# Moving two bias computations and a mask product from DVE to Pool in a fused attention and expert-routing kernel

## The chip, the cores and the metric

One Trainium2 chip, one of its cores. The metric is the device time of one execution in microseconds (us). The engines are called PE (TensorE), DVE (VectorE), ACT (ScalarE), Pool (GpSimd) and SP (SyncE, which here only issues transfers).

## The reference

The input has 32 sequences of 64 tokens with 256 features. A layer of cross attention and a layer of routed experts are added to it, each behind a normalisation without weights:

```python
def _layernorm(x, axis=-1, eps=1e-05):
    m = jnp.mean(x, axis=axis, keepdims=True)
    v = jnp.var(x, axis=axis, keepdims=True)
    return (x - m) / jnp.sqrt(v + eps)
...
x = x + jnp.tanh(g_xattn[0]) * _L0_xattn_ref(_layernorm(x), ctx_2048, ctx_2048)
x = x + jnp.tanh(g_ffn[0]) * _L0_ffn_ref(_layernorm(x), router_weight, gate_up_proj, down_proj)
```

The attention works on 8 heads a sequence, whose scores are 256 by 256 over a depth of 8. The experts:

```python
probs = jax.nn.softmax(x @ router_weight.T)          # 64 experts
top_v, top_i = jax.lax.top_k(probs, 8)
comb = comb.at[jnp.arange(T)[:, None], top_i].add(top_v)
for each expert e:
    gate, up = jnp.split(x @ w_gu[e].T, 2, axis=-1)
    acc = acc + comb[:, e:e+1] * (silu(gate) * up @ w_d[e].T)
```

## The kernel before, in words

The 2048 tokens lie in 16 tiles of 128 rows. Each engine has its own instruction stream, written out by hand in the order in which it runs; semaphores tie the streams together, and no scheduler moves anything. `need(engine, semaphore, value)` makes the engine's queue wait, and all that is written behind it waits too.

The attention loop is a software pipeline over the tiles. `turn(T)` on each engine does, for several tiles at once, one stage each; an offset `d` picks the tile `T.b + d`. In a turn, DVE does the row maxima of tile b's first scores (`take_max`, eight reductions `MX<-SC`, L804), the statistics of the first normalisation of tile b+3 (`ln1_stats`), the update of X by the attention of tile b-3 (`residual`, L820) and its statistics (`ln2`), the routing of tile b-4 (`largest`, `route_rest`, `route_end`) and the places of its rows for tile b-5 (`positions`, `indices_of`). PE computes first scores (`SC<-KP,QC`, L1440), second scores (`ST<-QC,KP`, L1460), the weighted sums (`OX<-PE_T,V`, L1477) and small transposes; ACT the exponentials (L1249) and the two normalisations (`XN<-X,RS`, L1195 and L1210). SP moves keys and queries through memory and back, a tile ahead.

A normalisation is one ACT instruction, x times scale plus bias. The scale is the variance to the power of -1/2, which Pool computes (`deviation`, L653, `RS<-MV,NHALF`, 128x1); the bias is minus the mean times this scale, which DVE computes (`bias`, L779, `RS<-MV,RS`, 128x1). DVE's bias waits for Pool's power by `rstd1` or `rstd2`, and ACT's normalisation waits for the bias by `bias1` or `bias2`.

Routing leaves the probabilities `PR`, the bf16 mask of the eight largest `MASK`, and their product `PRM` (L881), which is read only in the expert stage, when DVE picks the weights (`order_weight`, L894). `keep` on Pool (L674, `GOES`) puts the tile's list of row destinations aside once `ranked` says that it is written.

Pool also sends the rows. `dispatch` issues eight indirect transfers a tile (L685, `x_rows<-XN,IDX`), some tied to the progress of PE's second scores, and `fills` fills the row buffer in memory with zeros in the earlier turns. In a turn Pool's order is: the power for tile b+2, the low part of a key (`key_low`, L660), the power for tile b-3, fill, dispatches of tile b-5, keep. After the 16 turns the stages of the last tiles are written out by hand: `end(...)` on Pool, and on DVE a list of `attended`, `route_rest`, `route_end`, `scaled` (the bias), `placed`.

The expert stage starts when all rows have been sent: SP waits for `dispatched` and loads the rows of 64 experts in turn, PE multiplies, and the weighted results are added up tile by tile at the end.

Of the kernel before, what the change touches and what calls it, by code (L numbers as in the profile page):

```python
# [114 lines left out]
def build(nc, x, keys, vals, g_attn, g_ffn, rwt, wexp, out, debug=None):  # L115
    with ExitStack() as ctx:
# [161 lines left out]
        bias1 = sem("bias1")  # L278
# [24 lines left out]
        bias2 = sem("bias2")  # L303
# [307 lines left out]
        def _(pool):  # L611
# [158 lines left out]
        def _(dve):  # L770
# [92 lines left out]
            def route_rest(T):  # L863

                s = T.slot(-4)
                need(dve, rexp, T.count(-4, 1, 1))
                nc.vector.reciprocal(RSE[:, s], SE[:, s]).then_inc(route, 1)
                need(dve, route, T.count(-4, 8, 2))
                nc.vector.tensor_scalar(PR[:, s], EX[:, s], RSE[:, s], None, ALU.mult).then_inc(route, 1)
                hold(dve, DVE_H, route, T.count(-4, 8, 3))  # L870
                nc.vector.max(TOP[:, s], PR[:, s]).then_inc(route, 1)
                hold(dve, DVE_H, route, T.count(-4, 8, 4))
                nc.vector.match_replace(REST[:, s], TOP[:, s], PR[:, s], -1.0).then_inc(route, 1)

            def route_end(T):

                s = T.slot(-4)
                need(dve, route, T.count(-4, 8, 5))
                nc.vector.tensor_scalar(MASK[:, s], REST[:, s], 0.0, None, ALU.is_lt).then_inc(route, 1)
                need(dve, route, T.count(-4, 8, 6))  # L880
                nc.vector.tensor_tensor(PRM[:, T.b - 4], PR[:, s], MASK[:, s], ALU.mult).then_inc(route, 1)  # L881
                nc.vector.tensor_tensor(SEEN[:, T.slot(-3)], SEEN[:, s], MASK[:, s], ALU.add).then_inc(route, 1)
                if T.has(-4 - XS):
                    need(dve, kept, T.count(-4 - XS, 1, 1))
# [20 lines left out]
            for n in range(2):  # L905
                bias(Turn(0), n, MV1, RS1, rstd1, bias1)
# [26 lines left out]
            def scaled(t):  # L933
                bias(Turn(t + 3), -3, MV2, RS2, rstd2, bias2)

            def turn(T):
                if T.has(0):
                    take_max(T, 0)
                if T.has(2):
                    bias(T, 2, MV1, RS1, rstd1, bias1)  # L940
# [8 lines left out]
                if T.has(-3):  # L949
                    bias(T, -3, MV2, RS2, rstd2, bias2)  # L950
# [39 lines left out]
            scaled(t + 1)  # L990
# [7 lines left out]
            scaled(t + 2)  # L998
# [5 lines left out]
            scaled(t + 3)  # L1004
# [114 lines left out]
            dve.wait_ge(kept, TILES)  # L1119
            dve.wait_ge(route, 8 * TILES)  # L1120
# [57 lines left out]
        def _(act):  # L1178
# [11 lines left out]
            def normalise1(T, d):  # L1190
# [3 lines left out]
                need(act, bias1, T.count(d, 1, 1))  # L1194
# [10 lines left out]
            def normalise2(T):  # L1205
# [3 lines left out]
                need(act, bias2, T.count(-3, 1, 1))  # L1209
# [3 lines left out]
            def put_max(T, d, h):  # L1213
# [4 lines left out]
                if h and T.has(-4):  # L1218
                    need(act, route, T.count(-4, 8, 1))
# [207 lines left out]
        def _(pe):  # L1427
# [219 lines left out]
            pe.wait_ge(route, 8 * TILES)  # L1647
# [141 lines left out]
```

## Time and the profile before

| | |
|---|---|
| median of 3 runs | 660.96 us (657.65 to 661.4) |
| the profiled execution's own time | 659.62 us |
| its span, first to last instruction | 657.9 us |
| mean granted TensorE clock | 0.923 of 2.4 GHz |
| DVE busy | 501.9 us, 76% of the span |
| PE busy | 514.6 us, 78% |
| ACT busy | 435.1 us, 66% |
| Pool busy | 353.8 us, 54% |

The span is that of one execution; its own time of 659.62 us holds some 1.7 us around the span. Busy shares are means over stages that differ: the attention loop runs up to about 297 us, the last tiles' stages to about 349 us, the experts behind that.

### The profile page before, as it was taken

The page shows a single profiled execution, that of the slowest core. Times are in us where ns is not written, and L with a number is a line of the kernel's source. Part 1 is how long each engine was busy: PE and PEld are TensorE (multiplying, and loading weights), DVE is VectorE, ACT ScalarE, POOL GpSimd, SP SyncE. Part 2 cuts the span into 40 slices and gives each one's busy share as a digit, 9 for nine tenths or more (in the row PEclk, how much of TensorE's full clock was granted, in tenths as well). Part 3 has the DMA queues.
Part 4 walks back from the last instruction along what each step waited for, and adds up shares of the span by engine and source line. Part 5 has one row for each costly group of instructions (what it writes and reads, how often), then busy time and mean ns, then how long its engine had stood idle before and what let it go on. Part 6 is the DMA issues. An engine that isn't in the chain of part 4 may idle for free.

```text
span 657.9 us, 14643 instructions
## 1 busy us (share of the span) xinstructions
PE 514.6 (78%) x4084; PEld 410.7 (62%) x4084; DVE 501.9 (76%) x1389; ACT 435.1 (66%) x911; POOL 353.8 (54%) x393
## 2 busy tenths in 40 slices
PE   0389879999999999987303999899998999991555
PEld 0265546566666665655102998899988989981443
DVE  3658758999989998875473778889887878870777
ACT  4558758777767777767300888789887887878000
POOL 8511112666666564567771377667777667774000
PEclk9999989999989998978655999999999999996678
DMA  6888877878877787932334698899988898943996
GB/s 140 160 243 201 225 162 189 227 220 219 225 215 217 197 192 181 261 140 100 108 116 128 186 291 264 285 276 281 276 278 278 257 281 265 289 143 127 416 422 242
DMA packets 75649, 146.74 MB, mean 223 GB/s; under 512 B 14104, under 2 KB 50986, under 8 KB 73552
## 3 DMA queue, kind: packets, MB, share of 16 engines
q1 hardware_dynamic: 56816, 97.71, 52.6%
q0 software_dynamic: 16176, 45.27, 20.9%
q10 hardware_dynamic: 2608, 3.15, 2.1%
q8 instruction: 25, 0.41, 0.3%
q14 instruction: 24, 0.20, 0.1%
HBM read 90.34 MB, written 59.92 MB: 228 GB/s over the span
## 4 chain that ended last, share of the span: by engine, by line
SPq 23%; DVE 20%; PE 18%; issue 14%; DMA 11%; POOL 10%; ACT 4%; POOLq 0%; DVEq 0%; ACTq 0%
SPq L546 8%; DVE MX L804 8%; POOL x_rows L685 8%; PE ST L1460 6%; SPq L550 5%; PE OX L1477 5%; SPq L535 4%; DVE OT L1149 3%; DMA out_dram<-OT 3%; SPq L497 3%; PE SC L1440 2%; ACT PE_T L1249 2%; DMA X<-x_rows 2%; DMA y_rows<-PE_T,IDX 2%; DMA KP<-k_scr 1%
## 5 line engine op out<-in xcount | busy, mean ns | idle before, releaser
L1249 ACT ACTIVATE PE_T<-ST 128x512 f32<-128x512 f32 x256 | 139.1, 597 | 69.5 <-PE ST L1460 68.9
L804 DVE TENSOR_REDUCE MX<-SC 128x4 f32<-128x1024 f32 x128 | 154.6, 1215 | 35.6 <-PE SC L1440 35.0
L740 POOL DMA_INDIRECT y_rows<-PE_T,IDXE x128 | 135.1, 1055 | 72.5 <-issue 33.5
L685 POOL DMA_INDIRECT x_rows<-XN,IDX x128 | 125.6, 981 | 64.3 <-issue 30.4
L1684 PE MATMUL SC<-XTP,WP 128*128 128x320 f32 x768 | 124.6, 311 | 0.0
L1684 PEld LDWEIGHTS SC<-XTP,WP 128*128 128x128 f32 x768 | 114.6, 190 | 0.0
L1460 PE MATMUL ST<-QC,KP 128*128 128x256 f32 x512 | 108.5, 329 | 6.9 <-ACT PE_T L1249 5.3
L1460 PEld LDWEIGHTS ST<-QC,KP 128*128 128x128 f32 x512 | 76.0, 200 | 47.0 <-ACT PE_T L1249 28.8
L1440 PE MATMUL SC<-KP,QC 32*128 32x256 f32 x512 | 59.6, 333 | 45.0 <-DMA QC<-q_scr 20.7
L1440 PEld LDWEIGHTS SC<-KP,QC 32*128 32x128 f32 x512 | 39.2, 198 | 61.3 <-issue 29.2
L1332 ACT CAST XTP<-ST 128x768 fp32r<-128x768 f32 x64 | 44.3, 693 | 45.1 <-PE ST L1672 41.9
L1477 PE MATMUL OX<-PE_T,V 128*32 128x256 f32 x1024 | 73.4, 407 | 0.0
L1053 DVE TENSOR_TENSOR XTP<-ST,XTP 128x768 fp32r<-128x768 f32 x64 | 52.6, 822 | 26.8 <-ACT XTP L1332 26.2
L1670 PE MATMUL ST<-IDENT,XE 128*128 128x128 f32 x256 | 44.1, 282 | 33.1 <-DMA XE<-x_rows 19.3
L1059 DVE TENSOR_TENSOR WP<-W,WP 128x768 fp32r<-128x768 f32 x64 | 61.0, 955 | 2.7 <-ACT WP L1339 1.6
L1696 PE MATMUL ST<-WP,HP 128*128 128x256 f32 x384 | 61.0, 294 | 2.3 <-ACT PE_T L1364 2.3
L1670 PEld LDWEIGHTS ST<-IDENT,XE 128*128 128x128 f32 x256 | 31.7, 143 | 40.5 <-DMA XE<-x_rows 20.4
L1339 ACT CAST WP<-W 128x768 fp32r<-128x768 f32 x64 | 53.2, 833 | 0.0
L1696 PEld LDWEIGHTS ST<-WP,HP 128*128 128x128 f32 x384 | 49.6, 189 | 3.9 <-DVE HP L1080 1.7
L1741 PE MATMUL SC<-ACC,DIAG 128*128 128x256 f32 x80 | 25.7, 492 | 31.7 <-DMA ACC<-y_rows 26.1
L1741 PEld LDWEIGHTS SC<-ACC,DIAG 128*128 128x128 f32 x80 | 19.9, 255 | 37.4 <-issue 33.4
L653 POOL TENSOR_TENSOR RS<-MV,NHALF 128x1 f32<-128x1 f32 x32 | 18.2, 569 | 46.4 <-DVE MV L792 28.9
(156 smaller groups left out, 812.6 us busy)
## 6 DMA issues: line engine op xcount, KB each, us to landing
W<-experts_dram SPq DMA_DIRECT2D x64, 384.0 KB
XE<-x_rows SPq DMA_DIRECT2D x128, 144.0 KB
ACC<-y_rows SPq DMA_DIRECT2D x16, 1024.0 KB, 10.0
x_rows<-FILL POOLq DMA_DIRECT2D x16, 576.0 KB
QC<-q_scr SPq DMA_DIRECT2D x56, 128.0 KB, 5.2
X<-x_rows SPq DMA_DIRECT2D x64, 72.0 KB
k_scr<-KS SPq DMA_DIRECT2D x16, 256.0 KB
q_scr<-QS SPq DMA_DIRECT2D x16, 256.0 KB, 2.8
```

The lines of the kernel that those rows point to most:

```text
L685: pool.indirect_dma_start(x_rows, bass.IndirectOffsetOnAxis(ap=IDX[:, rows, k:k + 1], axis=0), XN2[:, rows, :], None).then_inc(dispatched[ ...
L740: pool.indirect_dma_start(y_rows, bass.IndirectOffsetOnAxis(ap=IDXE[:, n % YS, j:j + 1], axis=0), Y[:, n % YS, j, :], None, bounds_check=T ...
L804: nc.vector.tensor_reduce(MX[:, u // 4].rearrange("p r (j g) -> p j r g", j=2)[:, :, :, group(u) % 4], SC[:, u % 2, :, :].rearrange("p j ( ...
L1059: nc.vector.tensor_tensor(WP[:, w, 1], W[:, n % SLOTS, :], WP[:, w, 0].bitcast(F32), ALU.subtract).then_inc(w_low, 1)
L1249: nc.scalar.activation(PE_T[:, h % EXP_RING, :], ST[:, j, :], ACT.Exp, scale=SCALE).then_inc(exp_done, 1)
L1339: nc.scalar.copy(WP[:, w, 0], W[:, n % SLOTS, :]).then_inc(w_high, 1)
L1440: mm = nc.tensor.matmul(SC[:, u % 2, j, r * D:(r + 1) * D], QC[rows, s0, group(u), r * P:(r + 1) * P], KP[rows, s0, head(u, j), :], start= ...
L1460: mm = nc.tensor.matmul(ST[:, j, r * D:(r + 1) * D], KP[:, s1, head(u, j), r * P:(r + 1) * P], QC[:, s1, group(u), :], start=True, stop=True)
L1477: mm = nc.tensor.matmul(OX[32 * g:32 * g + 32, p * D:(p + 1) * D], V[:, s, r, at:at + 32], PE_T[:, h % EXP_RING, r * D:(r + 1) * D], start ...
L1670: mm = nc.tensor.transpose(XP[:, k, j * P:(j + 1) * P], XE[:, s, j, k * P:(k + 1) * P], IDENT[:, :])
L1684: mm = nc.tensor.matmul(GU[:, b, c, :], WP[:, n % WS, wa, k * 2 * I + c * I:k * 2 * I + (c + 1) * I], XTP[:, n // 2 % 2, xa, k, own(n)], s ...
L1696: mm = nc.tensor.matmul(YP[j][0:ROWS_J[j]], HP[:, b, ha, chunk(n, j)], WP[:, n % WS, wa, 4 * I:], start=(at == 0), stop=(at == len(PRODUCT ...
```

## The change

`deviation` on Pool gets a second instruction, the bias, behind the power. It waits for the power by the semaphore that the power raises, `rstd1` or `rstd2`, which now count two a tile. `bias` on DVE goes, with its calls in the turns (for tile b+2, between max 0 and the update of X; for tile b-3, between max 2 and `largest`) and the three calls of `scaled` in the last tiles. ACT's normalisations wait for `rstd1` and `rstd2`. The product `PRM` leaves `route_end` on DVE and becomes a second instruction of `keep` on Pool, so `kept` counts two a tile and `route` seven instead of eight. Since `PR` has three slots, DVE now waits in `route_rest` for the product of the tile three before.

```diff
@@ Pool
                 nc.gpsimd.tensor_tensor(rs[:, s, 0:1], mv[:, s, 1:2], NHALF[:, :], ALU.pow).then_inc(done, 1)
+                need(pool, done, T.count(d, 2, 1))
+                nc.gpsimd.tensor_scalar(rs[:, s, 1:2], mv[:, s, 0:1], rs[:, s, 0:1], -1.0, ALU.mult, ALU.mult).then_inc(done, 1)
...
                     nc.gpsimd.tensor_copy(GOES[:, T.b - 5], XN2[:, T.row_slot(-5), DEST:ROW].bitcast(U16)).then_inc(kept, 1)
+                    nc.gpsimd.tensor_tensor(PRM[:, T.b - 5], PR[:, T.slot(-5)], MASK[:, T.slot(-5)], ALU.mult).then_inc(kept, 1)
@@ DVE
-            def bias(T, d, mv, rs, ready, done):
-                s = T.slot(d)
-                need(dve, ready, T.count(d, 1, 1))
-                nc.vector.tensor_scalar(rs[:, s, 1:2], mv[:, s, 0:1], rs[:, s, 0:1], -1.0, ALU.mult, ALU.mult
-                                        ).then_inc(done, 1)
...
-                need(dve, route, T.count(-4, 8, 2))
+                need(dve, route, T.count(-4, 7, 2))
+                if T.has(-4 - PW):
+                    need(dve, kept, T.count(-4 - PW, 2, 2))
                 nc.vector.tensor_scalar(PR[:, s], EX[:, s], RSE[:, s], None, ALU.mult).then_inc(route, 1)
...
-                nc.vector.tensor_tensor(PRM[:, T.b - 4], PR[:, s], MASK[:, s], ALU.mult).then_inc(route, 1)
...
-                if T.has(2):
-                    bias(T, 2, MV1, RS1, rstd1, bias1)
                 if T.has(-3):
                     residual(T)
...
-                if T.has(-3):
-                    bias(T, -3, MV2, RS2, rstd2, bias2)
                 if T.has(-4):
                     largest(T)
...
-            scaled(t + 1)
...
-            scaled(t + 2)
...
-            scaled(t + 3)
@@ ACT
-                need(act, bias1, T.count(d, 1, 1))
+                need(act, rstd1, T.count(d, 2, 2))
...
-                need(act, bias2, T.count(-3, 1, 1))
+                need(act, rstd2, T.count(-3, 2, 2))
```

DVE's instructions at the start of an ordinary turn, before the change. `QS` is the low part of the queries, which ends the turn before; `MX` are max 0, max 1 and max 2; `RS` is the bias, `X` the update, `ST` and `MV` its statistics.

```order
L799 TENSOR_TENSOR QS<-XN,QS 128x256 [waits norm1,q_out0]
L804 TENSOR_REDUCE MX<-SC 128x2x2 [waits scored]
L779 TENSOR_SCALAR RS<-MV,RS 128x1 [waits rstd1]
L820 SCALAR_TENSOR_TENSOR X<-ST,TG,X 128x256 [waits misc_c]
L823 BN_STATS ST<-X 128x6 [waits att]
L804 TENSOR_REDUCE MX<-SC 128x2x2 [waits scored]
L828 BN_AGGR MV<-ST 128x2 [waits att]
L830 TENSOR_SCALAR MV<-MV 128x1 [waits att]
L804 TENSOR_REDUCE MX<-SC 128x2x2 [waits scored]
L779 TENSOR_SCALAR RS<-MV,RS 128x1 [waits rstd2]
```

The same place on DVE after the change.

```order
L794 TENSOR_TENSOR QS<-XN,QS 128x256 [waits norm1,q_out0]
L799 TENSOR_REDUCE MX<-SC 128x2x2 [waits scored]
L815 SCALAR_TENSOR_TENSOR X<-ST,TG,X 128x256 [waits misc_c]
L818 BN_STATS ST<-X 128x6 [waits att]
L799 TENSOR_REDUCE MX<-SC 128x2x2 [waits scored]
L823 BN_AGGR MV<-ST 128x2 [waits att]
L825 TENSOR_SCALAR MV<-MV 128x1 [waits att]
L799 TENSOR_REDUCE MX<-SC 128x2x2 [waits scored]
L847 TENSOR_REDUCE NM<-ST 128x1 [waits misc_a]
```

Both biases are gone, and with them DVE's waits for `rstd1` and `rstd2`.

Pool's instructions in the last tiles' stages before the change, from the third dispatch of tile 12 to the second of tile 14; the power is that of tile 15.

```order
L685 DMA x_rows<-XN,IDX 139392x288 x6
L674 COPY GOES<-XN 128x64 [waits ranked]
L685 DMA x_rows<-XN,IDX 139392x288 [waits place,ranked]
L685 DMA x_rows<-XN,IDX 139392x288 x3
L653 TENSOR_TENSOR RS<-MV,NHALF 128x1 [waits att]
L685 DMA x_rows<-XN,IDX 139392x288 x4
L674 COPY GOES<-XN 128x64 [waits ranked]
L685 DMA x_rows<-XN,IDX 139392x288 [waits ranked,place]
```

The same place on Pool after the change.

```order
L686 DMA x_rows<-XN,IDX 139392x288 x6
L674 COPY GOES<-XN 128x64 [waits ranked]
L675 TENSOR_TENSOR PRM<-PR,MASK 128x64
L686 DMA x_rows<-XN,IDX 139392x288 [waits place,ranked]
L686 DMA x_rows<-XN,IDX 139392x288 x3
L651 TENSOR_TENSOR RS<-MV,NHALF 128x1 [waits att]
L653 TENSOR_SCALAR RS<-MV,RS 128x1 [waits rstd2]
L686 DMA x_rows<-XN,IDX 139392x288 x4
L674 COPY GOES<-XN 128x64 [waits ranked]
L675 TENSOR_TENSOR PRM<-PR,MASK 128x64
L686 DMA x_rows<-XN,IDX 139392x288 [waits ranked,place]
```

A product now stands behind each copy and a bias behind each power, ahead of the next dispatches.

## Rows read from the trace of the kernel before

**Rows 1.** Page, part 4: shares of the chain that ended last, by engine

```profile
SPq 23%; DVE 20%; PE 18%; issue 14%; DMA 11%; POOL 10%; ACT 4%; POOLq 0%; DVEq 0%; ACTq 0%
```

**Rows 2.** Chain of waits, turns 7 and 8: start, duration, engine, output, line

```profile
150.65 1.14 DVE MX L804
...
156.29 1.05 POOL x_rows L685
...
157.35 0.25 POOL GOES L674
157.59 0.54 POOL RS L653
```

**Rows 3.** Timeline of DVE, turn 8: start, duration, instruction, idle time before

```profile
158.16 0.21 DVE L779 TENSOR_SCALAR RS<-MV,RS 128x1 f32<-128x1 f32 x1 [0.34 <-POOL RS L653]
...
161.67 0.21 DVE L779 TENSOR_SCALAR RS<-MV,RS 128x1 f32<-128x1 f32 x1
161.79 0.22 DVE L852 TENSOR_REDUCE NM<-ST 128x1 f32<-128x64 f32 x1
```

**Rows 4.** Line L779: idle time of its engine before it, and times

```profile
  POOL RS L653: 6.0, 9
```

**Rows 5.** Timeline of PE, turns 7 to 9

```profile
153.94 0.81 PE L1460 MATMUL ST<-QC,KP 128*128 128x256 f32 x4
...
156.05 0.74 PE L1440 MATMUL SC<-KP,QC 32*128 32x256 f32 x8
...
160.40 0.50 PE L1440 MATMUL SC<-KP,QC 32*128 32x256 f32 x4 [0.18 <-DVE MX L804]
...
172.77 0.74 PE L1440 MATMUL SC<-KP,QC 32*128 32x256 f32 x8
```

**Rows 6.** Timeline of PE, turns 5 and 6

```profile
106.19 0.74 PE L1440 MATMUL SC<-KP,QC 32*128 32x256 f32 x8
...
109.86 0.75 PE L1440 MATMUL SC<-KP,QC 32*128 32x256 f32 x8
...
120.56 0.74 PE L1460 MATMUL ST<-QC,KP 128*128 128x256 f32 x4
...
122.61 0.74 PE L1440 MATMUL SC<-KP,QC 32*128 32x256 f32 x8
```

**Rows 7.** Timeline of PE, turns 14 and 15

```profile
259.27 0.74 PE L1440 MATMUL SC<-KP,QC 32*128 32x256 f32 x8
...
275.67 0.74 PE L1440 MATMUL SC<-KP,QC 32*128 32x256 f32 x8
```

**Rows 8.** Timeline of Pool, the last tiles' stages

```profile
297.42 0.57 POOL L653 TENSOR_TENSOR RS<-MV,NHALF 128x1 f32<-128x1 f32 x1 [1.46 <-DVE MV L830]
...
337.92 1.51 POOL L685 DMA_INDIRECT x_rows<-XN,IDX  x1 [0.16 <-issue]
339.74 0.97 POOL L685 DMA_INDIRECT x_rows<-XN,IDX  x1 [0.30 <-issue]
```

**Rows 9.** Chain of waits behind the last dispatch

```profile
347.36 2.46 DMA x_rows<-XN,IDX
...
350.25 0.59 SPq L550
```

**Rows 10.** Chain of waits, between turns 3 and 4

```profile
85.04 3.39 issue
```

**Rows 11.** Timeline of Pool, turn 8

```profile
158.84 0.73 POOL L660 TENSOR_TENSOR KS<-KR,KS 128x256 fp32r<-128x256 f32 x1 [0.71 <-ACT KS L1188]
```

**Rows 12.** Groups of instructions on Pool: busy us, mean ns | idle before

```profile
L637 POOL TENSOR_SCALAR_AFFINE_SELECT SELC<-SELC 128x8 f32<-128x8 f32 x1 | 0.2, 193 | 0.1
```

**Rows 13.** Single lines: count, duration in ns, least/median/most, first and last start

```profile
L660 POOL TENSOR_TENSOR KS<-KR,KS x16: 712/725/728, 5.8 to 243.9; 128x256 fp32r<-128x256 f32 x16
L799 DVE TENSOR_TENSOR QS<-XN,QS x16: 416/420/426, 7.9 to 257.8; 128x256 fp32r<-128x256 f32 x16
L881 DVE TENSOR_TENSOR PRM<-PR,MASK x16: 224/224/226, 101.4 to 327.6; 128x64 f32<-128x64 f32 x16
```

More of the change, by code:

```diff
@@ L867, in route_rest @@
                 nc.vector.reciprocal(RSE[:, s], SE[:, s]).then_inc(route, 1)
-                need(dve, route, T.count(-4, 8, 2))
+                need(dve, route, T.count(-4, 7, 2))
+                if T.has(-4 - PW):
+                    need(dve, kept, T.count(-4 - PW, 2, 2))
                 nc.vector.tensor_scalar(PR[:, s], EX[:, s], RSE[:, s], None, ALU.mult).then_inc(route, 1)
-                hold(dve, DVE_H, route, T.count(-4, 8, 3))
+                hold(dve, DVE_H, route, T.count(-4, 7, 3))
                 nc.vector.max(TOP[:, s], PR[:, s]).then_inc(route, 1)
-                hold(dve, DVE_H, route, T.count(-4, 8, 4))
+                hold(dve, DVE_H, route, T.count(-4, 7, 4))
                 nc.vector.match_replace(REST[:, s], TOP[:, s], PR[:, s], -1.0).then_inc(route, 1)
@@ L877, in route_end @@
                 s = T.slot(-4)
-                need(dve, route, T.count(-4, 8, 5))
+                need(dve, route, T.count(-4, 7, 5))
                 nc.vector.tensor_scalar(MASK[:, s], REST[:, s], 0.0, None, ALU.is_lt).then_inc(route, 1)
-                need(dve, route, T.count(-4, 8, 6))
-                nc.vector.tensor_tensor(PRM[:, T.b - 4], PR[:, s], MASK[:, s], ALU.mult).then_inc(route, 1)
+                need(dve, route, T.count(-4, 7, 6))
                 nc.vector.tensor_tensor(SEEN[:, T.slot(-3)], SEEN[:, s], MASK[:, s], ALU.add).then_inc(route, 1)
                 if T.has(-4 - XS):
-                    need(dve, kept, T.count(-4 - XS, 1, 1))
+                    need(dve, kept, T.count(-4 - XS, 2, 1))
                 nc.vector.tensor_tensor_scan(XN2[:, T.row_slot(-4), DEST:ROW].bitcast(U16), ONES[:, 0:E], MASK[:, s],
@@ L904, in _ @@
                 ln1_stats(Turn(0), n)
-            for n in range(2):
-                bias(Turn(0), n, MV1, RS1, rstd1, bias1)
             ln1_stats(Turn(0), 2)
@@ L931, in attended @@
                 ln2(Turn(t + 3))
-            def scaled(t):
-                bias(Turn(t + 3), -3, MV2, RS2, rstd2, bias2)
             def turn(T):
@@ L1065, in _ @@
                 if at % K8 == 0:
-                    dve.wait_ge(kept, at // K8 + 1)
-                    dve.wait_ge(route, 8 * (at // K8) + 7)
+                    dve.wait_ge(kept, 2 * (at // K8) + 2)
                 order_weight(at // K8, at)
@@ L1118, in _ @@
                 expert_step(0, n)
-            dve.wait_ge(kept, TILES)
-            dve.wait_ge(route, 8 * TILES)
+            dve.wait_ge(kept, 2 * TILES)
             with dve.Fori(1, E // SLOTS - 1) as i:
@@ L1218, in put_max @@
                 if h and T.has(-4):
-                    need(act, route, T.count(-4, 8, 1))
+                    need(act, route, T.count(-4, 7, 1))
                 if h and T.has(-5):
@@ L1232, in shares @@
                 s = T.slot(-4)
-                need(act, route, T.count(-4, 8, 1))
+                need(act, route, T.count(-4, 7, 1))
                 if T.has(-5) and T.b < TILES:
@@ L1503, in before_it @@
                 s, to = T.slot(-5), pos_ps(T.b - 5)
-                need(pe, route, T.count(-5, 8, 8))
+                need(pe, route, T.count(-5, 7, 7))
                 nc.tensor.matmul(to, UPPER[:, :], MASK[:, s], start=True, stop=False)
@@ L1646, in _ @@
             pe.wait_ge(dve_const, 8)
-            pe.wait_ge(route, 8 * TILES)
+            pe.wait_ge(route, 7 * TILES)
             pe.wait_ge(place, 4 * TILES)
```

2 lines of the change are left out of this document (removed).

## The prediction

> A turn below is one pass of the attention loop, numbered by the tile whose first scores it computes; "scores 0" is the pair of first-score groups that opens a turn on PE, "max 0" to "max 7" are the eight DVE reductions of a turn. Times are in us.
>
> **What bounds the kernel now.** I read the chain of waits first. DVE and PE hold some 20% each of the span, SP's queue 23%, most of that in the expert stage, which the edit does not touch [rows 1]. The edit acts in the attention loop (to about 297) and in the last tiles' stages (to about 349). In an ordinary turn the chain [rows 2] goes from DVE's max 5 over PE's scores and sums to two row dispatches on Pool, Pool's copy, Pool's power, and only then to DVE's bias. So DVE waits for Pool: its timeline shows it idle 0.34 before the first bias [rows 3]. Ahead of this line DVE sat idle for Pool 9 times, 6.0 in all, among them once at the start and once, the longest, in the last tiles [rows 4].
>
> What would be late next? The trace has turns that answer it. Scores 0 of turns 8 and 9 start at 156.05 and 172.77, a period of 16.72 [rows 5]. Turn 5 has the same work on PE, ACT and DVE, but Pool has no rows to dispatch before it, so its power is early: 106.19 to 122.61, period 16.42 [rows 6]. There the second pair of score groups runs as one block at 109.86; in turn 8 it is cut in two, the second half waiting 0.18 for a late max 1. Turn 14 has neither the first bias nor the first normalisation, and still takes 259.27 to 275.67, 16.40 [rows 7]. So without the wait for Pool a turn is bound by a loop through two engines: max 2 to max 5 on DVE, then from max 5 to the next turn's second pair on PE, which max 2 awaits. The first bias lies outside that loop.
>
> After the loop Pool is the bound. From its power at 297.42 to the last dispatch at 347.36 it runs with no gap but one of some 0.30 before each of 38 dispatches [rows 8, 9], and the chain goes on from the last dispatch's landing to SP's loads of expert rows [rows 9].
>
> **The change, part by part.** The first normalisation's bias leaves DVE, with its wait of 0.34. Max 1 comes early enough, PE's second pair runs as one block, and max 2 waits for it as in turn 5. Worth 16.72 - 16.42 = 0.30 a turn in turns 6 to 13, eight (in turn 12 the wait had just been met; I count it as the others).
>
> The second normalisation's bias lies between max 2 and max 3, inside the loop. The instruction behind it starts 0.12 later [rows 3]: worth 0.12 a turn, in turns 5 to 15. ACT reads this bias only behind three more pairs of its own work; Pool's later delivery is hidden by that.
>
> The masked probabilities lie behind max 5, where DVE has only to be back for max 0, and max 0 waits for PE's scores 0. Removing them gives 0 in the loop; without this cover it would be their 0.22 a turn [rows 13].
>
> The loop: 8 x 0.42 + 3 x 0.12 = 3.7 less. ACT is close behind: in turn 8 it stretched PE's last second scores from 0.74, as in turn 5, to 0.81 [rows 5, 6]. At 16.30 it has a little slack left by turn 5's pattern, so I leave the sum. Turns 0 to 4 give nothing: their chain runs on transfers, PE and ACT, and the 3.39 before turn 4 takes up what turn 3 gains [rows 10]. At the start the low part of the first keys comes 0.3 later on Pool and the low part of the first queries earlier on DVE; both feed the same chain of transfers: 0, within 0.3.
>
> In a turn Pool gets the multiplication and one bias ahead of the low part of a key, which now sits idle 0.71 for ACT [rows 11], and one bias ahead of a dispatch that waits longer than that for DVE. I cost these at 0. Without that cover they would be 0.6 and 0.3 on Pool, with the key's write and the second normalisation behind them. DVE's new wait, for the masked probabilities of three tiles before, is met more than a turn ahead; in the last tiles too Pool has put tile 12's aside well before DVE asks: 0.
>
> In the last tiles nothing covers Pool. Behind 297.42 stand three biases and four multiplications (the fifth follows the last dispatch). Neither is on Pool before. **Bias**: below, a select of 128x8, 0.19, with its wait fully hidden; above, the power, 0.57, with the 0.10 that Pool idled before a select which waits for its own semaphore [rows 8, 12]. I take the select and that wait, 0.30, since DVE's bias too takes 0.21, a select's time, and the power's length is its arithmetic. **Multiplication**: below, the copy of 64 columns with one input, 0.25 [rows 2]; above, the key subtraction of 256 columns with two inputs, 0.72 [rows 13]. A fixed part like the select's and the rest by columns gives 0.19 + (0.72 - 0.19) / 4 = 0.33, which I take. Sum: 3 x 0.30 + 4 x 0.33 = 2.2 more, with ends at 3 x 0.19 + 4 x 0.25 = 1.6 and 3 x 0.67 + 4 x 0.72 = 4.9. DVE's longest wait for Pool goes, but Pool's next dispatch indices were ready microseconds ahead: 0.
>
> The trace prices such a move: the same 256-column subtraction takes 0.42 on DVE and 0.72 on Pool, 1.7 times [rows 13]. The Trainium skill, "GPSIMD Engine Reference", section "Performance versus the Vector engine", advises against this direction, with 1.96 times for a two-input operation; by its factor the four multiplications would come to 1.5 instead of 1.3, and the result 0.2 later.
>
> Net: -3.7 + 2.2 = -1.5. The profiled execution took 659.62, of which 657.9 is the span; it would become 658.1. The median of the runs shown is 660.96, 1.3 above it; the result will be a median too, so I state 660.96 - 1.5 = **659.5**.
>
> **Rivals.**
> (a) DVE alone bounds the loop, and all that is taken from it counts: 0.34 + 0.21 at the first bias, 0.12, 0.22, so 0.89 in 8 turns and 0.34 in 3, 8.1 less; with the tail, net -5.9: 655.1. For it: DVE has hardly another idle moment in turns 6 to 9. Against: turns 5 and 14, where it has them, and waits for PE.
> (b) Slower: Pool's price in the last tiles. If both operations cost their upper ends, 4.9, the net is +1.2: 662.2. It decides the sign from 3.7, that is 0.53 for each of the seven. For it: the power's 0.57 on one column. Against: the select's 0.19.
> (c) Another train sets the loop's pace once the wait is gone (transfers of keys and queries, as before turn 4, or ACT) and it gives nothing back: +2.2, 663.2. Against: turn 5 ran at 16.42 with the same transfers and the same ACT work.
> (d) Pool and DVE exclude each other at SBUF. One row may show it: a dispatch took 1.51, not 0.97, while DVE ran the long subtractions of the weights [rows 8]. Two new operations caught so are 2 x 0.54 = 1.1: 660.6. Against: Pool's key subtraction, beside all kinds of DVE work, lies within 0.712 and 0.728 in 16 cases [rows 13]. The Trainium skill, "SBUF — State Buffer", section "Who interferes with whom", states that a VectorE instruction with two SBUF inputs and a GpSimd instruction that reads SBUF shut each other out for the whole instruction; this is (d)'s mechanism.
>
> **How the numbers follow.** Forecast 0.60, (a) 0.10, (b) 0.13, (c) 0.10, (d) 0.07. That the code does not do what it says is excluded by the instruction lists. The runs shown differ by 3.7 among themselves. Range: from (a), 655.1, to just above (c), 663.5. A measurement of this kernel can tell about 1%, 6.6, from no change: faster than 654.3 needs (a) and a cheap tail, 0.06; slower than 667.6 needs (b) and (c) together and more, 0.04; within, 0.90.
>
> **What the profile of the changed kernel would show.** DVE's idle time ahead of the update of X gone; scores 0 to scores 0 at 16.3 in turns 6 to 8; max 2 waiting for PE; Pool's power of tile 13 some 3.7 earlier; from there to the last dispatch 52.1 instead of 49.9; Pool's bias near 0.2, its multiplication near 0.33. I am wrong if the turn stays above 16.5, or if a new Pool operation takes over 0.5.

## The result and the profile after

The changed kernel takes 665.21 us (median of 16 runs, 662.75 to 668.96), the kernel before 660.81 (16 runs alongside). The ratio is 1.0079, 95% interval 1.0054 to 1.0104: slower by 0.8%, some 5 us, where 1.5 us less was forecast. Ratios here are estimated from the single executions, without those over 1.5% above the fastest of their kernel, so they are not the quotients of the medians, which is 1.0067 here. The profiled execution took 667.46 us, its span is 665.6, its mean granted TensorE clock 0.913 instead of 0.923. Times below are in us.

I look first at the wait that was to go. DVE's timeline at the start of turn 8, after the change: start, duration, instruction, idle time before.

```profile
159.77 1.23 DVE L799 TENSOR_REDUCE MX<-SC 128x4 f32<-128x1024 f32 x1 [0.35 <-PE SC L1422]
160.92 0.47 DVE L815 SCALAR_TENSOR_TENSOR X<-ST,TG,X 128x256 f32<-128x256 f32 x1
161.42 0.43 DVE L818 BATCH_NORM_STATS2 ST<-X 128x6 f32<-128x256 f32 x1
161.77 1.21 DVE L799 TENSOR_REDUCE MX<-SC 128x4 f32<-128x1024 f32 x1
```

It is gone: the update of X stands right behind max 0, where DVE sat idle 0.34 and then computed the bias [rows 3]. Now the period of the turns, by PE's scores 0, as in [rows 5].

```profile
125.11 0.74 PE L1422 MATMUL SC<-KP,QC 32*128 32x256 f32 x8
...
142.95 0.73 PE L1422 MATMUL SC<-KP,QC 32*128 32x256 f32 x8
...
159.23 0.74 PE L1422 MATMUL SC<-KP,QC 32*128 32x256 f32 x8
...
177.07 0.74 PE L1422 MATMUL SC<-KP,QC 32*128 32x256 f32 x8
```

Turn 7 takes 16.28, and so do 5, 9, 11 and 13: the forecast was 16.30. But turns 6 and 8 take 17.84, and so do 10, 12 and 14. The stretches of turns 5 to 8, cut some 2 us ahead of the scores 0, each line with its length, the busy time of PE, its weight loads, DVE, ACT and Pool, then TensorE's granted clock, the DMA share and GB/s:

```profile
106.90:123.20 16.30, 15.07 (x147) 9.98 (x146) 14.24 (x35) 13.09 (x28) 7.96 (x11) 1.00 0.74 185
123.20:141.00 17.80, 16.70 (x148) 10.93 (x148) 16.29 (x39) 13.14 (x28) 11.78 (x17) 0.90 0.86 244
141.00:157.30 16.30, 15.05 (x147) 9.93 (x146) 14.12 (x35) 13.09 (x28) 11.17 (x16) 1.00 0.82 215
157.30:175.20 17.90, 16.81 (x148) 10.96 (x148) 16.15 (x38) 13.24 (x28) 11.65 (x17) 0.90 0.82 223
```

The same view of the kernel before, turns 6 to 9:

```profile
123.15:139.87 16.72, 15.36 (x150) 10.18 (x146) 15.61 (x39) 13.16 (x26) 10.62 (x14) 1.00 0.81 224
139.87:156.59 16.72, 15.35 (x150) 10.19 (x146) 15.60 (x39) 13.17 (x26) 10.60 (x14) 1.00 0.81 223
156.59:173.32 16.73, 15.36 (x150) 10.19 (x146) 15.62 (x39) 13.17 (x26) 10.61 (x14) 1.00 0.84 222
173.32:191.53 18.21, 16.92 (x150) 10.96 (x146) 15.53 (x40) 13.10 (x26) 10.59 (x14) 0.91 0.78 211
```

The long turns are those in which the clock fell. Before, that was turns 9 and 13 of the ten from 5 to 14; after, every second one. Within turn 6 of the changed kernel, microsecond by microsecond, PE alone:

```profile
132.00:133.00 1.00, 0.39 (x6) 1.00 1.00 264
133.00:134.00 1.00, 1.00 (x8) 0.90 0.98 221
134.00:135.00 1.00, 1.00 (x6) 0.50 1.00 282
...
136.00:137.00 1.00, 1.00 (x13) 0.50 1.13 226
137.00:138.00 1.00, 1.00 (x8) 0.89 1.12 216
```

PE waits for max 3 (0.61, in the line with busy 0.39), and a microsecond later its clock is 1.2 GHz instead of 2.4, for (0.10 + 3 x 0.50 + 0.11) / 0.50 = 3.4. That wait by itself is not enough: turn 7 has the same one, and its clock stays whole.

```profile
150.57 0.50 PE L1422 MATMUL SC<-KP,QC 32*128 32x256 f32 x4 [0.59 <-DVE MX L799]
```

In turn 6 matmuls and exponentials behind the fall come late, and the turn is 1.56 longer than its neighbour. Ten turns from 5 to 14 took 169.5 before (max 0 at 106.73 to 276.22) and 170.6 after (109.36 to 279.96). Without a drop they would take some 163 after and 166.5 before: the shortening is there, and the longer turns with a fallen clock take it back.

Pool in the last tiles, as in [rows 8]: the power of tile 13, an ordinary product, that of tile 14, and the last dispatch.

```profile
299.63 0.59 POOL L651 TENSOR_TENSOR RS<-MV,NHALF 128x1 f32<-128x1 f32 x1
300.32 0.26 POOL L653 TENSOR_SCALAR RS<-MV,RS 128x1 f32<-128x1 f32 x1
300.74 1.04 POOL L686 DMA_INDIRECT x_rows<-XN,IDX  x1 [0.16 <-issue]
...
308.13 0.25 POOL L674 COPY GOES<-XN 128x64 uint16<-128x64 uint16 x1
308.34 0.31 POOL L675 TENSOR_TENSOR PRM<-PR,MASK 128x64 f32<-128x64 f32 x1
308.82 1.02 POOL L686 DMA_INDIRECT x_rows<-XN,IDX  x1 [0.17 <-issue]
...
341.86 0.26 POOL L674 COPY GOES<-XN 128x64 uint16<-128x64 uint16 x1
342.06 1.03 POOL L675 TENSOR_TENSOR PRM<-PR,MASK 128x64 f32<-128x64 f32 x1
343.26 1.56 POOL L686 DMA_INDIRECT x_rows<-XN,IDX  x1 [0.16 <-issue]
...
352.80 0.97 POOL L686 DMA_INDIRECT x_rows<-XN,IDX  x1 [0.30 <-issue]
```

The same places before:

```profile
298.18 1.02 POOL L685 DMA_INDIRECT x_rows<-XN,IDX  x1 [0.20 <-issue]
...
305.54 0.25 POOL L674 COPY GOES<-XN 128x64 uint16<-128x64 uint16 x1
305.95 0.97 POOL L685 DMA_INDIRECT x_rows<-XN,IDX  x1 [0.16 <-issue]
...
337.52 0.24 POOL L674 COPY GOES<-XN 128x64 uint16<-128x64 uint16 x1
```

That stretch was 49.94 [rows 8, 9] and is 53.17: 3.2 more, not 2.2. From power to dispatch it is 1.11 instead of 0.76, and some 0.35 more for the other two powers as well. From copy to dispatch it is 0.69 instead of 0.41 with an ordinary product, and 1.40 instead of 0.40 in tile 14. All multiplications together:

```profile
L675 POOL TENSOR_TENSOR PRM<-PR,MASK x16: 304/314/1033, 126.6 to 354.0; 128x64 f32<-128x64 f32 x16
```

Fifteen of the sixteen took about 0.31; that of tile 14 took 1.03. It ran beside DVE's long subtraction of the weights:

```profile
341.91 2.00 DVE L1043 TENSOR_TENSOR WP<-W,WP 128x768 fp32r<-128x768 f32 x2 [1.21 <-issue]
```

So the tail adds 3 x 0.35 for biases, 3 x 0.28 for ordinary multiplications and 1.0 for that of tile 14, 2.9 in all; the rest is dispatches that run a little longer.

### The profile page after: what moved, and what is told of

The parts are those of the page before. It is cut to its first block, busy times and chain, and to the rows that moved or that the text cites. A ratio compares the mean times of both kernels' runs of the same rounds, so it can differ in the third digit from the quotient of the medians.

```text
span 665.6 us, 14654 instructions
## 1 busy us (share of the span) xinstructions
PE 517.3 (78%) x4084; PEld 412.1 (62%) x4084; DVE 496.5 (75%) x1341; ACT 434.4 (65%) x911; POOL 370.1 (56%) x441
## 4 chain that ended last, share of the span: by engine, by line
PE 33%; DMA 15%; DVE 15%; issue 11%; SPq 11%; ACT 8%; POOL 5%; POOLq 0%; DVEq 0%; ACTq 0%
PE ST L1442 9%; PE OX L1459 8%; DVE MX L799 6%; DMA y_rows<-PE_T,IDX 5%; PE SC L1666 4%; PE SC L1422 4%; ACT PE_T L1231 4%; SPq L544 4%; POOL x_rows L686 4%; DMA out_dram<-OT 3%; DVE OT L1131 3%; SPq L548 2%; DMA X<-x_rows 2%; PE ST L1678 2%; SPq L533 2%
## 5 line engine op out<-in xcount | busy, mean ns | idle before, releaser
L741 POOL DMA_INDIRECT y_rows<-PE_T,IDXE x128 | 137.1, 1071 | 72.5 <-issue 32.9
L1442 PE MATMUL ST<-QC,KP 128*128 128x256 f32 x512 | 110.1, 331 | 8.7 <-ACT PE_T L1231 7.4
L1422 PE MATMUL SC<-KP,QC 32*128 32x256 f32 x512 | 56.3, 328 | 44.2 <-DMA KP<-k_scr 26.6
L1459 PE MATMUL OX<-PE_T,V 128*32 128x256 f32 x1024 | 75.0, 414 | 0.0
L1459 PEld LDWEIGHTS OX<-PE_T,V 128*32 128x32 f32 x1024 | 28.1, 114 | 23.1 <-issue 6.9
L1346 ACT COPY PE_T<-ST 128x256 f32<-128x256 f32 x128 | 41.0, 372 | 1.5 <-PE OX L1678 1.5
```

Source lines behind the costliest of these rows:

```text
L741: pool.indirect_dma_start(y_rows, bass.IndirectOffsetOnAxis(ap=IDXE[:, n % YS, j:j + 1], axis=0), Y[:, n % YS, j, :], None, bounds_check=T ...
L1422: mm = nc.tensor.matmul(SC[:, u % 2, j, r * D:(r + 1) * D], QC[rows, s0, group(u), r * P:(r + 1) * P], KP[rows, s0, head(u, j), :], start= ...
L1442: mm = nc.tensor.matmul(ST[:, j, r * D:(r + 1) * D], KP[:, s1, head(u, j), r * P:(r + 1) * P], QC[:, s1, group(u), :], start=True, stop=True)
L1459: mm = nc.tensor.matmul(OX[32 * g:32 * g + 32, p * D:(p + 1) * D], V[:, s, r, at:at + 32], PE_T[:, h % EXP_RING, r * D:(r + 1) * D], start ...
```

## The experiments

The theory: **(A)** what the loop gains by shorter turns, the granted clock takes back, since PE's clock falls more often when the turn is shorter; what is left is Pool's price in the last tiles. Rivals: the loop gains nothing because work went to Pool; the start costs the difference; chance. All kernels below ran five rounds against the kernel before, 12 runs each (9 for the last; 29 to 35 of the kernel before). "Clock" is the mean over all executions and the whole span, its standard error 0.0005 to 0.0023; "drops" counts the turns 5 to 14 with a fallen clock in the one profiled execution.

| kernel | median | before | ratio, 95% interval | clock | turn without drop | drops |
|---|---|---|---|---|---|---|
| before | | 660.88 to 661.74 | | 0.921 to 0.923 | 16.72 | 2 |
| after2 (changed, again) | 665.43 | 660.88 | 1.0062, 1.0032 to 1.0091 | 0.9156 | 16.29 | 5 |
| part_start | 662.31 | 660.88 | 1.0016, 0.9989 to 1.0042 | 0.9224 | 16.73 | 2 |
| part_loop | 660.88 | 660.88 | 0.9979, 0.9947 to 1.0011 | 0.9157 | 16.29 | 5 |
| part_tail | 664.29 | 660.88 | 1.0054, 1.0027 to 1.0081 | 0.9225 | 16.74 | 3 |
| tail_no14 | 663.46 | 661.74 | 1.0032, 1.0005 to 1.0058 | 0.9198 | 16.74 | 3 |
| tail_three | 660.65 | 661.74 | 0.9987, 0.9957 to 1.0017 | 0.9230 | 16.75 | 2 |
| wait_moved | 660.37 | 660.88 | 0.9993, 0.9970 to 1.0016 | 0.9168 | 16.40 | 4 |
| loop_slow2 | 660.11 | 661.52 | 0.9988, 0.9963 to 1.0013 | 0.9168 | 16.29 | 5 |
| loop_slow3 | 662.60 | 660.88 | 1.0022, 0.9994 to 1.0051 | 0.9189 | 16.50 | 3 |
| loop_warm | 656.49 | 661.74 | 0.9914, 0.9883 to 0.9945 | 0.9234 | 16.28 | 4 |
| loop_warm_both | 654.12 | 661.52 | 0.9890, 0.9857 to 0.9924 | 0.9278 | 16.28 | 1 |
| before_warm | 659.46 | 661.52 | 0.9973, 0.9941 to 1.0006 | 0.9254 | 16.73 | 2 |
| after_warm | 664.27 | 661.52 | 1.0035, 1.0003 to 1.0068 | 0.9171 | 16.28 | 4 |
| after_warm_both | 661.63 | 660.88 | 1.0022, 0.9991 to 1.0053 | 0.9201 | 16.28 | 2 |
| best_b | 654.84 | 660.88 | 0.9906, 0.9876 to 0.9935 | 0.9274 | 16.29 | 0 |

### The change again, and its three parts

after2 is the changed kernel. The parts are the kernel before with sets of tiles whose biases and products Pool makes (B1, B2 for the two normalisations, PP for the products), each with semaphores of its own:

```diff
+B1 = set(range(3))                                               # part_start
+B1, B2, PP = set(range(3, 16)), set(range(13)), set(range(11))    # part_loop
+B2, PP = set(range(13, 16)), set(range(11, 16))                   # part_tail
...
+                if T.tile(d) in (B1 if rs is RS1 else B2):
+                    need(pool, done, T.count(d, 1, 1))
+                    nc.gpsimd.tensor_scalar(rs[:, s, 1:2], mv[:, s, 0:1], rs[:, s, 0:1], -1.0, ALU.mult, ALU.mult)
...
+                    if T.b - 5 in PP:
+                        nc.gpsimd.tensor_tensor(PRM[:, T.b - 5], PR[:, T.slot(-5)], MASK[:, T.slot(-5)], ALU.mult)
```

> The changed kernel once more, for a second profile of it. If the clock of TensorE is the cause in the loop, its granted clock falls again in the middle of every second turn from turn 6 on, five times or so up to turn 14, with turns of 16.3 and 17.8 us in turns. If what the first profile shows is chance of one execution, the drops lie elsewhere and are about three, as before. The time should be 1.005 to 1.010 of before by either.

> Only the first three tiles' first biases on Pool, all else as before. If the start carries part of the loss (the first profile has the first scores of turn 0's second half 1.5 us later), the time is 1.2 to 1.8 us longer and the first keys' low parts come 0.3 and 0.7 us later on Pool. If that 1.5 us was chance among the transfers, the time is that of before, within 0.7 us.

> Only the turns: the first biases of tiles 3 to 15, the second biases of tiles 0 to 12 and the products of tiles 0 to 10 on Pool; start and last tiles as before. My forecast's step says 3.7 us less. The theory of the clock says that an undisturbed turn shrinks to 16.3 us but TensorE's clock falls in more turns, at 1.6 us each, so that the time is between 1 us less and 1.5 us more. The rival, that only the start and the last tiles cost, keeps the 3.7 us less.

> Only the last tiles: the second biases of tiles 13 to 15 and the products of tiles 11 to 15 on Pool; all else as before. My forecast's step says 2.2 us more. From the first profile of the change I now expect 2.8 to 3.4 us more: a bias of 0.26 us with a gap of 0.10 us before it, a product of 0.31 us, and one product of 1.03 us where DVE runs the long subtractions of the weights. If the last tiles hid it, it would be 0.

The changed kernel repeats: 1.0062, with the same turns. Part by part, in us of the kernel before: the loop -1.4 (-3.5 to 0.7), the last tiles 3.6 (1.8 to 5.4), the start 1.1 (-0.7 to 2.8); together 3.3, where the whole change gives 4.1. The last tiles agree with the 2.8 to 3.4 expected. The loop, -1.4 by the ratio and 0 by the medians, lies at theory A's range of 1 less to 1.5 more and short of the forecast's 3.7 less. The start is not decided by the times. The loop's part has the short turns and the low clock, the other two neither. Two stretches of part_loop, turns 7 and 8 (columns as above):

```profile
139.14:157.00 17.86, 16.77 (x150) 10.83 (x146) 15.14 (x36) 13.11 (x26) 11.40 (x17) 0.90 0.77 214
157.00:173.28 16.28, 15.04 (x150) 10.10 (x146) 15.03 (x36) 13.20 (x26) 11.52 (x17) 1.00 0.85 223
```

The mean clocks say the same over all executions: at 0.9227 a span of 659 holds 2 x 0.0773 x 659 = 102 us at 1.2 GHz, at 0.9157 it holds 111. The 9 more are 2.7 drops of 3.4 each. If all lay in the turns, 2.7 x 1.57 = 4.2 is what the 3.7 of the shortening was spent on; this is an estimate from above. Between the two profiled executions, with clocks of 0.923 and 0.912, the same sum gives some 15 more at 1.2 GHz, and the three more drops in turns 5 to 14 are 10 of them. The profiled execution of part_loop was also the slowest of its twelve.

### The last tiles

tail_no14 is part_tail with the product of tile 14 left on DVE; tail_three is the kernel before with one more dispatch ahead of the power of tile 13:

```diff
-PP = set(range(11, 16))
+PP = {11, 12, 13, 15}
```

```diff
-            end(TILES - 5, 2, TILES - 3)
+            end(TILES - 5, 3, TILES - 3)
```

> The part of the change in the last tiles alone (part_tail), but the masked probabilities of tile 14 stay on VectorE. In part_tail and in the changed kernel GpSimd's product of tile 14 ran beside VectorE's weight subtraction of 2 x 768 columns and took 1.03 us, where the others took 0.31. Theory A (the two engines hold each other up over SBUF, and that is the 1 us by which the last tiles cost more than forecast): from the power of tile 13 to the last dispatch 53.27 falls by 1.0 to 1.2 to about 52.2 us. Theory B (the subtraction's effect falls on whatever GpSimd does then): a dispatch beside it grows instead, from 1.0 to 1.5 or more, and the stretch falls by 0.3 to 0.7 only. The time falls from 664.3 by as much, to 663.1 (A) or 663.8 (B).

> The kernel before with one number changed: in the first of the stages behind the loop GpSimd issues three dispatches of tile 11, not two, ahead of the power of tile 13. Before, GpSimd stood idle for 1.46 us there and waited for VectorE's deviation. Theory A (GpSimd bounds the last tiles from that power on): the third dispatch (1.26 us with its gap) fits into that idle time, the last dispatch comes 1.2 to 1.3 us earlier, and the time falls by as much, to 659.6 us. Theory B (another train bounds the last tiles, so GpSimd's additions there were not what cost the change 3.3 us): the last dispatch stays, 660.9 us, with idle time elsewhere on GpSimd.

From the power to the last dispatch tail_no14 takes 298.88 to 350.82, 51.94, which is 1.33 less than part_tail's 53.27, a little more than theory A's 1.0 to 1.2. The dispatches beside the weight subtraction (DVE, 341.43 to 343.3):

```profile
341.04 0.24 POOL L696 COPY GOES<-XN 128x64 uint16<-128x64 uint16 x1
341.44 0.98 POOL L709 DMA_INDIRECT x_rows<-XN,IDX  x1 [0.16 <-issue]
342.73 1.41 POOL L709 DMA_INDIRECT x_rows<-XN,IDX  x1 [0.30 <-issue]
```

A dispatch still grows to 1.41, but the 1.03 is gone: theory A's size, with B's long dispatch, which the kernel before has too (1.51 [rows 8]). In the median, 663.46 and 664.29 cannot be told apart. In tail_three the power starts at 299.71 with 0.56 idle before it, and the last dispatch at 348.35: 48.64, 1.30 less than before's 49.94, as forecast. So Pool does bound these stages. In the median, 0.9987, a gain of that size cannot be told from none.

### Does the shorter turn lower the clock, or the moved work?

wait_moved leaves all work on DVE and only puts the first bias later; loop_slow2 and loop_slow3 are part_loop with a statistics instruction done twice, at the turn's end and behind max 0:

```diff
                 if T.has(0):
                     take_max(T, 0)
-                if T.has(2):
-                    bias(T, 2, MV1, RS1, rstd1, bias1)
...
                 if T.has(-3):
                     ln2(T)
+                if T.has(2):
+                    bias(T, 2, MV1, RS1, rstd1, bias1)
```

```diff
+                if T.b:
+                    need(dve, again, T.b - 1)
+                    nc.vector.bn_stats(ST_AGAIN[:, :], X[:, at, :]).then_inc(again, 1)
                 nc.vector.bn_stats(ST1[:, s], X[:, at, :]).then_inc(ln1, 1)
```

```diff
                     take_max(T, 0)
+                if T.b and T.has(2):
+                    need(dve, again, T.b - 1)
+                    nc.vector.bn_stats(ST_AGAIN[:, :], x_at(T, 2)).then_inc(again, 1)
```

> The kernel before, and of the first bias only its place is changed: VectorE computes it not behind the maxima of unit 0 (where it waited 0.34 us for GpSimd's power in each turn) but ahead of the maxima of unit 2. No work moves to GpSimd and none leaves VectorE. Theory A (the shorter turn by itself makes the clock fall more often): undisturbed turns of 16.28 to 16.4 us as in the loop's part of the change, mean clock down from 0.9225 to 0.916, the time within 1.5 us of the kernel before, 660 to 662 us. Theory B (the clock fell for what the change put on GpSimd or took off VectorE): turns of 16.3, the clock at 0.9225, the time 3 to 6 us below the kernel before, 655 to 658 us.

> This is the loop's part of the change alone (part_loop), and VectorE computes the row statistics of the tile after the next ones twice in the turns 1 to 12, the second time into a scratch tile: 0.47 us more of VectorE's work per turn by the rows of that instruction (0.43 us and its gap), which makes the undisturbed turn as long as in the kernel before, 16.7 to 16.8 us. Theory A (the clock falls the more often the shorter the turn, so the shortening is worth nothing and its loss costs nothing): mean granted clock over the executions back from 0.916 to 0.921 to 0.923, the time within 1.5 us of part_loop, 659 to 662 us. Theory B (the drops do not depend on the turn's length, but on where the moved work stands): clock stays at 0.916 and the time rises by 12 times 0.47, to 666 us.

> The loop's part of the change, and VectorE computes the statistics of a tile a second time (0.47 us, into a scratch tile) right behind the maxima of unit 0, where the kernel before waited for GpSimd. Where they were added at the turn's end they fell in a wait for scores and left the turn at 16.29 us. Theory A (turn length): turns of 16.5 to 16.75 us, drops in 2 to 4 of the turns 5 to 14, mean clock back to 0.921 to 0.923, the time within 1.5 us of part_loop, 659 to 662 us. Theory B (the clock follows where the work stands, not the length): clock 0.916, 13 times 0.3 to 0.47 on the time, 664.5 to 667 us.

wait_moved, turns 7 and 8:

```profile
137.62:155.46 17.84, 16.63 (x150) 10.85 (x146) 15.54 (x39) 13.11 (x26) 10.59 (x14) 0.90 0.78 214
155.46:171.86 16.40, 14.89 (x150) 10.08 (x146) 15.57 (x39) 13.19 (x26) 10.68 (x14) 1.00 0.79 221
```

This is theory A at its plainest, since no work has to move for it. Nothing went to Pool, the turn went from 16.72 to 16.40, and the clock from 0.921 to 0.9168, with drops in every second turn, and the time is the kernel before's, not the 655 to 658 of the rival. loop_slow2 missed its aim: the second statistics fell in DVE's wait for scores 0. In part_loop, at the start of turn 9, that wait is 0.36:

```profile
173.28 1.23 DVE L830 TENSOR_REDUCE MX<-SC 128x4 f32<-128x1024 f32 x1 [0.36 <-PE SC L1471]
```

In loop_slow2, at the end of turn 7, both statistics run and no wait is left before max 0:

```profile
154.53 0.41 DVE L818 BATCH_NORM_STATS2 ST_AGAIN<-X 128x6 f32<-128x256 f32 x1
154.87 0.40 DVE L819 BATCH_NORM_STATS2 ST<-X 128x6 f32<-128x256 f32 x1
...
157.62 1.23 DVE L835 TENSOR_REDUCE MX<-SC 128x4 f32<-128x1024 f32 x1
```

The turn stayed at 16.29 and the clock at 0.9168, so it cannot tell the two theories apart; it shows that 0.4 of DVE's work there is free. loop_slow3 made the turn 16.50, with 3 drops and a clock of 0.9189, half way back; its median, 662.6, lies just above theory A's range and below B's, so this run does not decide.

These kernels do not separate the turn's length from PE's waits in it. In a turn without a drop PE stands idle (the turn's length less PE's busy time) for 1.36 before, 1.25 in part_loop, 1.51 in wait_moved and 1.06 in loop_slow3, so the sum does not order them by their drops. The longest single wait does so for the first three, with 0.54, 0.60 and 0.73, but in loop_slow3 it is 0.42, and the clock is not above the kernel before's (0.9189 against 0.9211, standard errors 0.0012 and 0.0008). Shown is that the turns shortened here, with or without Pool, come with more drops; why they do stays open.

### Filling TensorE's waits

PE issues the four matmuls of the first scores twice, in unit 4 alone or in units 4 and 6; the second time they write the same values to the same place.

```diff
-                    for r in range(MT):
+                    for r in [r for r in range(MT)] * (2 if u in (4, 6) else 1):
                         for j in range(2):
```

loop_warm (4) and loop_warm_both (4, 6) are part_loop with it, after_warm (4) and after_warm_both (4, 6) the changed kernel, before_warm (4, 6) the kernel before.

> This is the loop's part of the change alone (part_loop), and TensorE issues the four matmuls of the scores of unit 4 twice in each turn, over the same PSUM values: 0.37 us of work that falls in the 0.6 us in which it waits for the maxima of unit 3. Theory A (the clock gives the shortening back, and it falls because TensorE stands idle in each turn): the idle time before the scores of unit 5 goes from about 0.6 to 0.2 us, the turn stays at 16.28 us, and the drops of the clock, now in every second turn at 1.57 us each, become rarer: 0 to 3 in turns 5 to 14 instead of 5, so 3 to 8 us less than part_loop over those turns, 653 to 658 us. Theory B (the drops have nothing to do with that idle time, but come with the transfers or the time since the last one): drops in every second turn as before, 660.9 us. Theory C (TensorE sets the pace and the added matmuls lie on the path): turns of 16.65 us, 666 us.

> This is the loop's part of the change alone, and TensorE issues the four matmuls of the scores twice in unit 4 and in unit 6, ahead of both waits for maxima that an undisturbed turn has (0.59 and 0.56 us in part_loop, 0.36 and 0.57 us where unit 4 alone was doubled). Theory A (idle time of TensorE is what the clock falls for): idle time ahead of the two goes to 0.36 and 0.2 to 0.3 us, the mean clock rises over the 0.923 of the kernel with unit 4 doubled, to 0.927 or more, and the time falls below its 656.5 by 1 to 3 us. Theory B (there the gain came from something else): clock 0.923 and 656.5 us, or more, since the added matmuls of unit 6 lie on the path in a turn with a drop (0.37 us in each of some 4): 658 us.

> The kernel before, with the four matmuls of the scores issued twice in units 4 and 6 of each turn, ahead of its two waits of 0.5 us. Nothing of the change is in it. Theory A (idle time of TensorE alone makes the clock fall, and the shortened turn is worth its 0.44 us each when the clock is held): mean clock from 0.9227 to 0.926 or more, undisturbed turns still 16.72 us, time 1 to 3 us below the kernel before, 658 to 660 us, but 3 us or more above the loop's part with the same matmuls added. Theory B (the loop's part is worth nothing by itself and the added matmuls do it all): as fast as the loop's part with them, 656 us.

> The changed kernel, whole, with the four matmuls of the scores of unit 4 issued twice in each turn. Theory A (the changed kernel is slower by what its last tiles cost, 3.3 us, and by a gain of the loop that the clock takes back): mean clock from 0.916 to 0.922 or 0.923, the time from 665.3 down by 4 us to 661.3, so that it is no longer slower than the kernel before. Theory B (the gain of loop_warm is chance or comes only without the part in the last tiles): 665.3 us.

> The changed kernel, whole, with the four matmuls of the scores issued twice in units 4 and 6. With unit 4 alone the clock stayed at 0.917 and 1.5 us were gained; in the loop's part alone units 4 and 6 brought it from 0.916 to 0.928 and gained 5 us. Theory A (the loop is the same in both, so the clock answers in the same way): clock 0.924 to 0.928, the time 665.3 less 5, 659 to 661 us. Theory B (the part in the last tiles or the start sets the phase at which the clock locks to the turns, and unit 6 does not help here): clock 0.917, 664 us.

Useless work on PE makes the kernel faster: 0.9914 and 0.9890, while the turn without a drop stays at 16.28. Transfers, DVE and ACT do the same work in these kernels, so the clock answers to what PE does in these waits. The same matmuls in the kernel before give 0.9973. The distance between before_warm and loop_warm_both, 659.5 to 654.1, is 5.3, with the two intervals some 2 to 9: the loop's 3.7 fits, but the clocks differ as well (0.9254 and 0.9278), so its worth is not measured more closely. In the changed kernel the ratio went from 1.0062 to 1.0035 with unit 4 and to 1.0022 with both, 1.8 and 2.6 us, with the clock at 0.9171 and 0.9201; theory A had expected 4 and 5 us and 0.922 or more. On part_loop the same edits brought 4.3 and 5.9 (0.9979 to 0.9914 and 0.9890). With intervals of 2 us on either side of each the sizes are not firmly apart; whether the last tiles or the start weaken the effect stays open. It also differs from one execution to the next: in loop_warm the clock of single executions runs from 0.913 to 0.933, and the profiled one, at 0.923, still had 4 drops.

### The version that the experiments point to

best_b is loop_warm_both with tail_three's third dispatch.

> Three edits together, meant to be faster than both kernels: the loop's part of the change (first biases of tiles 3 to 15, second of 0 to 12, products of 0 to 10 on GpSimd, the last tiles' as before), the scores' matmuls of units 4 and 6 issued twice, and three dispatches instead of two ahead of the power of tile 13. The first two measured 654.1 us, the third took 1.3 us out of the stretch from that power to the last dispatch. If the effects add up: 653 us, ratio 0.987. If the loop's shorter turns leave GpSimd no idle time ahead of that power, the third is worth 0 and the time is 654.

Turns 7 to 9 of it, and PE's scores of turn 7:

```profile
140.05:156.35 16.30, 15.53 (x158) 10.56 (x154) 15.04 (x37) 13.19 (x26) 11.49 (x17) 1.00 0.81 229
156.35:172.64 16.29, 15.54 (x158) 10.59 (x154) 15.04 (x36) 13.19 (x26) 11.42 (x17) 1.00 0.83 228
172.64:189.40 16.76, 15.55 (x158) 10.59 (x154) 15.43 (x37) 13.29 (x26) 11.35 (x17) 1.00 0.85 223
```

```profile
146.03 0.74 PE L1471 MATMUL SC<-KP,QC 32*128 32x256 f32 x8
147.13 0.50 PE L1471 MATMUL SC<-KP,QC 32*128 32x256 f32 x4 [0.35 <-DVE MX L830]
150.57 0.73 PE L1471 MATMUL SC<-KP,QC 32*128 32x256 f32 x8
151.63 0.50 PE L1471 MATMUL SC<-KP,QC 32*128 32x256 f32 x4 [0.33 <-DVE MX L830]
```

The two waits are 0.35 and 0.33, where the changed kernel had 0.59 and 0.57, and in this execution the clock fell in none of the turns 5 to 14. That is more than the typical one: its clock of 0.940 is the highest of nine, whose mean is 0.9274. Turn 9 took 16.76 without a drop, and its cause is open. best_b beats the kernel before: 654.84, ratio 0.9906 (0.9876 to 0.9935), and by the medians the changed one too. The third dispatch adds nothing over loop_warm_both's 654.12, as the second half of the expectation says. Ahead of the power of tile 13 Pool had been idle only 0.11 in loop_warm_both, against 1.46 before. From max 0 of turn 15 to that power best_b takes 20.9 and loop_warm_both 19.7, from there to the last dispatch 48.7 and 49.8: the dispatch only changed places.

## Why the prediction was wrong

**The turn**: right for a turn whose clock is whole. 16.28 for 16.30, DVE's idle time ahead of the update gone. wait_moved even splits it: without the wait 16.40, for the 16.42 of the forecast, and all else that left DVE, the two biases and the product, makes the 0.12 from there to 16.28, which was the price put on the second bias alone. So the first bias's own length and the product were free in the loop, and Pool's additions there were hidden: part_loop has the short turns with all of them.

**The sum of the loop**, "8 x 0.42 + 3 x 0.12 = 3.7 less", is the step that failed. It took the turns' difference in undisturbed turns and carried it over, as if the clock were a given. The trace of before already had two turns of 18.2 in ten at a clock of 0.91. Shorter turns brought more of them, 1.57 each, and no rival had this in it. In place of 3.7 less the loop's part gave 1.4 less, with an interval from 3.5 less to 0.7 more. The sign went with it: 2.2 more in the last tiles would have been outweighed by the 3.7. The power of tile 13 came at 299.63, 2.2 later than before, where 3.7 earlier was expected: turns 5 to 14 took 1.1 more, and 2.6 of delay were there before them (max 0 of turn 5 at 109.36 instead of 106.73).

**The last tiles**: the mechanism was right, Pool bounds them; the size was off. The bias was put at 0.30 and cost 0.35: 0.26 for itself and 0.10 of waiting for the semaphore that the power raises. The multiplication was put at 0.33 and took 0.31, of which 0.28 shows; that is 1.4 times DVE's 0.22 for it [rows 13], less than the 1.7 of the key subtraction. But rival (d) came true once: a product beside DVE's subtraction took 1.03, 0.7 more than 0.33, and so met the forecast's own sign of being wrong, an operation over 0.5. The forecast of 52.1 for the stretch became 53.17. The Trainium skill, "SBUF — State Buffer", section "Who interferes with whom", says that a VectorE instruction with two SBUF inputs contends with a GpSimd instruction that reads SBUF; the trace agrees, 1.03 beside the subtraction and 0.31 elsewhere.

**The start**, 0 within 0.3: missed as well, as far as the first max 0. The five profiles of kernels with the first three biases on Pool (after, after2, part_start and both after_warm) have it at 22.38 to 22.77, mean 22.54; the twelve others have it at 21.44 to 22.28, mean 21.78. That is 0.76 later. Whether it lasts to the end is not shown: turns 0 to 4 take 82.9 to 87.3 in these profiles, with either start, and part_start's 1.1 has an interval that holds 0.

**The rivals**: (c)'s number, 663.2, was the nearest, since the loop gave little back, but its mechanism was not there: neither transfers nor ACT held the turn up. (b) asked for 0.53 for each of Pool's seven operations; they cost 0.35, 0.28 and once 1.0. (a) is refuted, since even with the clock held the turn is 16.28.

**The total**: the loop 0 to -1.4 instead of -3.7, the last tiles 3.2 to 3.6 instead of 2.2, and some 0.8 to 1.1 at the start, whose effect on the total is not proven, make up most of the 4 to 5 measured. The two profiled spans, 657.9 and 665.6, differ by more, 7.7: 0.9 up to the first max 0, 1.7 in turns 0 to 4, 1.1 in turns 5 to 14, -1.5 from there to the power of tile 13, 3.2 in the last tiles and 2.3 behind the last dispatch. Nothing ties the last to the edit: in after2 this stage takes 309.5, less than the 310.5 before.

## What to carry to other kernels

Before counting a shorter period as gained, look at the granted clock by periods of the loop, not only its mean: if some periods already show a fallen clock, a shorter one can bring more of them, and filling TensorE's waits with repeated matmuls may be worth more than the edit itself, as it was here (0.9914 and 0.9890 against 0.9979). Work moved off a busy engine costs its full length where the receiving engine has no idle time, so split such a move by stages and keep only the stage that gains. Before placing a small instruction of Pool beside a long two-input one of DVE, look at its length there: here it went from 0.31 to 1.03.

## What was not expected of the hardware

- TensorE's granted clock fell to 1.2 GHz for 3.4 us at a time, in every second turn of 16.3 us and in two of ten of 16.7 us. The turn of the changed kernel that held a fall was 1.56 to 1.57 us longer.
- Four repeated matmuls in one of PE's waits of a turn brought the loop's part from 0.9979 to 0.9914, four in each of two waits to 0.9890. In the kernel before, whose turn is longer, the eight gave 0.9973, not clear of 1.
- Pool: a 128x1 multiplication with a scalar took 0.26 us, and 0.10 passed before it for its own semaphore; a 128x64 product of two inputs took 0.31 us alone and 1.03 beside a 128x768 subtraction on DVE. A row dispatch took 0.97 alone and 1.41 to 1.56 there.
